# Row maxima turned by VectorE in 32x32 blocks, and value groups left undivided behind the third score tile

### What does this kernel compute?

```python
xn = _layernorm(x)
x = x + _L0_attn_ref(xn, ...) + _L0_ffn_ref(xn, ...)
# in the attention:
scores = jnp.einsum('bhqd,bhkd->bhqk', q, k) / math.sqrt(HD)
attn = jax.nn.softmax(scores, axis=-1)
out = jnp.einsum('bhqk,bhkd->bhqd', attn, v)
```

### What does the change do?

The maxima of a round are turned by VectorE (`transpose` of 128x32, four 32x32 blocks by themselves) into `negmax_turns`, three reductions after the cut is known; eight DMAs instead of two bring them to the query rows. The TensorE transposes, their turn in the ring of score banks, and ScalarE's copies are gone. The value group of a step is one pass over 512 queries instead of two over 256. In the steps with maxima it stands behind the third score tile and the first half of the second maximum tile; in the later steps behind the second score tile, or behind the third where it opens a new sum. The first score tiles on four banks wait for all maxima but the last.

```diff
@@ score_no
-    return GH * (NT * m + kt) + j + min(m, 2 * NG - 1) + (kt > 5 and m < 2 * NG - 1)
+    return GH * (NT * m + kt) + j
@@ sync: negmax_load
-                    sp.wait_ge(ring_read, turn_no(m) + 1)
+                sp.wait_ge(negmax_turned, m + 1)
                 for side in range(SIDES):
                     row = side * SIDE + KROWS
-                    sp.dma_start(q_words[row:row + 2, g, c, :, :],
-                                 negmax_rows[16 * side:16 * side + 16, :]).then_inc(negmax_in, 16)
+                    rows = q_words[row:row + 2, g, c, :, :].rearrange("a j (t b i) -> a (j t) b i", b=GH, i=STRIP)
+                    for b in range(GH):
+                        sp.dma_start(rows[:, :, b, :], negmax_turns[STRIP * b + 16 * side:STRIP * b + 16 * side + 16, :]).then_inc(negmax_in, 16)
@@ scalar
-            def negmax_copy(m):
-                e = turn_no(m)
-                act.wait_ge(ring_full, e + 1)
-                act.wait_ge(negmax_in, 32 * m)
-                nc.scalar.copy(negmax_rows[:, :], ps[0:32, ring_bank(e), 0:P]).then_inc(ring_read, 1)
@@ vector
+            def negmax_turn(m):
+                dve.wait_ge(negmax_split, m + 1)
+                if not isinstance(m, int) or m > 0:
+                    dve.wait_ge(negmax_in, 16 * NEGMAX_LOADS * m)
+                nc.vector.transpose(negmax_turns[:, :], negmax_parts[:, :]).then_inc(negmax_turned, 1)
...
             def half(m, c):
                 maxima(m + 1, 1 - c, range(OVER, 16))
                 dve.wait_ge(negmax_split, m + 1)
-                maxima(m + 2, c, range(OVER))
+                maxima(m + 2, c, range(3))
+                negmax_turn(m + 1)
+                maxima(m + 2, c, range(3, OVER))
@@ tensor
                 if e in (FIRST_WIDE, FIRST_WIDE + 1):
-                    pe.wait_ge(max_read, 2 * NG * 16)
+                    pe.wait_ge(max_read, 2 * NG * 16 - 1)
...
-            def negmax_turn_in_ring(m):
-                e = turn_no(m)
-                pe.wait_ge(negmax_split, m + 1)
-                pe.wait_ge(ring_read, ring_before(e))
-                pe.transpose(ps[:, ring_bank(e), 0:P], negmax_parts[:, :], ident).then_inc(ring_full, 1)
...
+            def weigh(m, kt):
+                g = m // 2
                 pe.wait_ge(ring_read, score_no(m, kt, GH - 1) + 1)
                 for j in range(GH):
+                    last = pe.matmul(ps[STRIP * j:STRIP * j + STRIP, ACC_BANKS[m], :], v_ones[:, g, kt, j, :], probs_of[(NT * m + kt) % 3][:, j, :],
+                                     start=(kt == 0), stop=(kt == NT - 1))
+                last.then_inc(probs_used, 1)
...
-                    for hf in range(2):
-                        score_tile(g, c, kt, 2 * hf)
-                        if paired:
-                            max_part(n + hf, 0)
-                        score_tile(g, c, kt, 2 * hf + 1)
-                        if paired:
-                            max_part(n + hf, 1)
-                        if kt == 2 and hf == 0 and 1 <= m < 2 * NG - 1:
-                            pe.wait_ge(acc_read, m)
-                        if before >= 0:
-                            weigh(before // NT, before % NT, hf)
-                        else:
-                            sgu_product(28 + 2 * step + hf)
-                    if kt == 5 and m + 1 < 2 * NG:
-                        negmax_turn_in_ring(m + 1)
+                    was_m, was_kt = (step - 2) // NT, (step - 2) % NT
+                    score_tile(g, c, kt, 0)
+                    if step < WIDE:
+                        max_part(n, 0)
+                    score_tile(g, c, kt, 1)
+                    if step < WIDE:
+                        max_part(n, 1)
+                    if step < 2:
+                        sgu_product(28 + 2 * step)
+                    elif step >= WIDE and was_kt > 0:
+                        weigh(was_m, was_kt)
+                    score_tile(g, c, kt, 2)
+                    if step < WIDE:
+                        max_part(n + 1, 0)
+                    if step >= 2 and (step < WIDE or was_kt == 0):
+                        if was_kt == 0 and was_m == 0:
+                            pe.wait_ge(gu_read, 2 * NT)
+                        elif was_kt == 0 and was_m < 2 * NG - 1:
+                            pe.wait_ge(acc_read, was_m)
+                        weigh(was_m, was_kt)
+                    score_tile(g, c, kt, 3)
+                    if step < WIDE:
+                        max_part(n + 1, 1)
+                    if step < 2:
+                        sgu_product(29 + 2 * step)
```

More of the change, by code:

```diff
@@ L65 @@
 STACK_LOADS = (8, 4)
+NEGMAX_LOADS = SIDES * GH
 WARM_UP = 16
@@ L79, in score_no @@
 def score_no(m, kt, j):
-    return GH * (NT * m + kt) + j + min(m, 2 * NG - 1) + (kt > 5 and m < 2 * NG - 1)
-def turn_no(m):
-    return score_no(m - 1, 5, GH - 1) + 1
+    return GH * (NT * m + kt) + j
 FIRST_WIDE = score_no(WIDE // NT, WIDE % NT, 0)
@@ L144, in build_kernel @@
         negmax = sb("negmax", [P, 2, SIDES, 8])
-        negmax_parts = sb("negmax_parts", [P, P])
-        negmax_rows = sb("negmax_rows", [2 * GH * 4, P])
+        negmax_parts = sb("negmax_parts", [P, STRIP])
+        negmax_turns = sb("negmax_turns", [P, STRIP])
         tile_exp_i = sb("tile_exp_i", [P, TILES], I32)
@@ L159, in build_kernel @@
         q_words, k_words = q_stack.bitcast(F32), k_stack.bitcast(F32)
-        cut = negmax_parts[:, 0:2 * GH * 4].rearrange("p (s a n) -> p s a n", s=SIDES, a=2)
-        cut_r = negmax_parts[:, 0:2 * GH * 4].bitcast(F32R).rearrange("p (s a n) -> p s a n", s=SIDES, a=2)
+        cut = negmax_parts[:, :].rearrange("p (s a n) -> p s a n", s=SIDES, a=2)
+        cut_r = negmax_parts[:, :].bitcast(F32R).rearrange("p (s a n) -> p s a n", s=SIDES, a=2)
         exp_w = words(0, E * WEXP).rearrange("p (e n) -> p e n", e=E)
@@ L266, in build_kernel @@
         split_step, negmax_split, negmax_turned = sem("split_step"), sem("negmax_split"), sem("negmax_turned")
-        negmax_copied, negmax_in = sem("negmax_copied"), sem("negmax_in")
+        negmax_in = sem("negmax_in")
         ring_full, ring_read, probs_used = sem("ring_full"), sem("ring_read"), sem("probs_used")
@@ L348, in negmax_load @@
             def negmax_load(m, g, c):
-                if m == 0:
-                    sp.wait_ge(negmax_copied, 1)
-                else:
-                    sp.wait_ge(ring_read, turn_no(m) + 1)
+                sp.wait_ge(negmax_turned, m + 1)
                 for side in range(SIDES):
                     row = side * SIDE + KROWS
-                    sp.dma_start(q_words[row:row + 2, g, c, :, :],
-                                 negmax_rows[16 * side:16 * side + 16, :]).then_inc(negmax_in, 16)
+                    rows = q_words[row:row + 2, g, c, :, :].rearrange("a j (t b i) -> a (j t) b i", b=GH, i=STRIP)
+                    for b in range(GH):
+                        sp.dma_start(rows[:, :, b, :], negmax_turns[STRIP * b + 16 * side:STRIP * b + 16 * side + 16, :]).then_inc(negmax_in, 16)
             def load_expert(e, loaded):
@@ L492, in _ @@
             high(1)
-            act.wait_ge(negmax_turned, 1)
-            nc.scalar.copy(negmax_rows[:, :], ps[0:32, 6, 0:P]).then_inc(negmax_copied, 1)
             shared_unit(5)
@@ L543, in _ @@
                         acc_copy(m - 1)
-                    if kt == 5 and m < 2 * NG - 1:
-                        negmax_copy(m + 1)
             def evacuate(i):
@@ L577, in _ @@
         def _(dve):
-            nc.vector.memset(negmax_parts[:, :], 0.0).then_inc(casts_ready, 1)
             nc.vector.memset(place[:, :, :, :].bitcast(F32), 0.0).then_inc(place_set, 1)
@@ L638, in negmax_cut @@
                 dve.wait_ge(max_read, 16 * (m + 1))
-                if m > 0:
-                    dve.wait_ge(negmax_turned, m)
                 nc.vector.tensor_copy(cut_r[:, :, 0, :], src).then_inc(split_step, 1)
@@ L670, in _ @@
             negmax_cut(0, 0)
+            negmax_turn(0)
             route(nc.vector.tensor_tensor(onehot, pick2, pickmax.unsqueeze(2).to_broadcast([P, NT, E]), ALU.is_equal))
@@ L717, in _ @@
             negmax_cut(1, 1)
+            negmax_turn(1)
             maxima(2, 0, range(OVER))
@@ L723, in _ @@
             maxima(2 * NG - 1, 1, range(OVER, 16))
+            negmax_turn(2 * NG - 1)
             def acc_copy(m):
@@ L921, in negmax_cut @@
                 pool.wait_ge(max_read, 16 * (m + 1))
-                pool.wait_ge(ring_full, turn_no(m - 1) + 1)
+                pool.wait_ge(negmax_turned, m)
                 nc.gpsimd.tensor_copy(cut_r[:, :, 0, :], src).then_inc(split_step, 1)
@@ L1052, in max_part @@
                     last.then_inc(max_scores, 1)
-            def negmax_turn(m, bank):
-                pe.wait_ge(negmax_split, m + 1)
-                pe.transpose(ps[:, bank, 0:P], negmax_parts[:, :], ident).then_inc(negmax_turned, 1)
             def max_pair(n):
@@ L1117, in _ @@
             pe.wait_ge(onehot_ready, 1)
```

(43 more changed lines are left out.)

### Where does the old version spend its time?

One profiled execution on the slowest core, in us unless ns is written; L12 is line 12 of the kernel. 1 busy time (PEld: TensorE's weight loads), 2 busy tenths in 40 slices (PEclk: granted clock), 3 DMA queues, 4 the chain that ended last, 5 costly groups with the idle time before them and its releaser, 6 DMA issues.

```text
span 354.7 us, 5892 instructions
## 1 busy us (share of the span) xinstructions
PE 338.1 (95%) x2076; PEld 170.1 (48%) x2077; DVE 218.3 (62%) x272; ACT 193.6 (55%) x362; POOL 107.2 (30%) x128
## 2 busy tenths in 40 slices
PE   6999998989999999999999989999999999999994
PEld 2564464443333333333333323336666666666783
DVE  6456599789999999999999960733612111121123
ACT  1474112467888888888888978891222222222200
POOL 7109954618752210606030050323500000000062
PEclk9999999999999999999999999999999999999999
DMA  7746517464370965000220004604111111101034
GB/s 225 249 146 164 106 58 228 126 148 83 91 212 17 423 273 181 4 2 2 72 109 3 3 0 190 272 2 148 36 38 48 41 54 36 59 30 44 15 106 146
DMA packets 18726, 37.14 MB, mean 105 GB/s; under 512 B 3301, under 2 KB 11109, under 8 KB 17541
## 3 DMA queue, kind: packets, MB, share of 16 engines
q1 hardware_dynamic: 14448, 30.03, 26.7%
q0 software_dynamic: 1264, 4.06, 3.8%
q10 hardware_dynamic: 2992, 2.75, 2.3%
HBM read 26.39 MB, written 10.22 MB: 103 GB/s over the span
## 4 chain that ended last, share of the span: by engine, by line
PE 55%; issue 24%; DVE 7%; POOL 5%; ACT 4%; DMA 3%; POOLq 0%; SPq 0%; DVEq 0%
PE ps L1150 21%; PE ps L1168 19%; PE ps L986 6%; DVE negmax L631 3%; ACT probs L522 2%; PE ps L1049 2%; POOL work L948 2%; POOL resid L941 1%; DMA work<-sorted_y,dest_i 1%; ACT resid L522 1%; PE ps L1243 1%; PE ps L1028 1%; PE ps L973 1%; DVE den L686 1%; DMA resid<-x 1%
## 5 line engine op out<-in xcount | busy, mean ns | idle before, releaser
L631 DVE TENSOR_REDUCE negmax<-ps 128x1 f32<-128x1024 f32 x128 | 153.6, 1222 | 21.0 <-PE ps L1049 20.6
L522 ACT ACTIVATE probs<-ps 128x512 f32<-128x512 f32 x172 | 92.9, 600 | 15.3 <-PE ps L1150 10.8
L1150 PE MATMUL ps<-stacks 50*128 50x512 f32 x256 | 93.5, 445 | 3.5 <-DVE negmax L631 1.3
L1049 PE MATMUL ps<-stacks 48*128 48x512 f32 x256 | 85.3, 445 | 0.0
L1150 PEld LDWEIGHTS ps<-stacks 50*128 50x128 f32 x256 | 38.5, 184 | 59.0 <-ACT probs L522 33.1
L1243 PE MATMUL ps<-arena,v_ones 128*128 x120 | 54.1, 593 | 0.0
L1168 PE MATMUL ps<-probs,v_ones 128*32 128x256 f32 (+1 forms) x640 | 53.2, 407 | 0.9 <-ACT work L534 0.7
L522 ACT ACTIVATE resid<-ps 128x512 f32<-128x512 f32 x84 | 45.8, 598 | 8.9 <-PE ps L1150 7.5
L747 DVE COPY v_ones<-ps 128x256 f32<-128x256 f32 x15 | 6.4, 425 | 66.7 <-PE ps L1219 66.7
L1049 PEld LDWEIGHTS ps<-stacks 48*128 48x128 f32 x256 | 35.5, 184 | 9.3 <-issue 4.5
L986 PE MATMUL ps<-work 128*128 128x512 f32 x64 | 33.5, 640 | 0.9 <-ACT probs L505 0.9
(11 more groups left out here) (137 smaller groups left out, 318.6 us busy)
## 6 DMA issues: line engine op xcount, KB each, us to landing
arena<-gate_up SPq DMA_DIRECT2D x8, 1024.0 KB, 7.0
arena<-down SPq DMA_DIRECT2D x8, 512.0 KB, 9.0
parts_k<-parts SPq DMA_DIRECT2D x8, 256.0 KB
parts_q<-parts SPq DMA_DIRECT2D x8, 256.0 KB
sorted_x<-den POOLq DMA_DIRECT2D x1, 1920.0 KB, 8.4
tile_x<-sorted_x SPq DMA_DIRECT2D x15, 128.0 KB, 2.0
sorted_y<-probs ACTq DMA_DIRECT2D x15, 128.0 KB, 1.7
stacks<-parts_k SPq DMA_DIRECT2D x6, 256.0 KB, 4.3
```

The lines of the kernel that those rows point to most:

```text
L522: nc.scalar.activation(probs_of[step % 3][:, j, :], ps[:, ring_bank(e), :], ACT.Exp, scale=HD ** -0.5).then_inc(ring_read, 1)
L631: nc.vector.tensor_reduce(negmax[:, c, side, 4 * jj + qt:4 * jj + qt + 1], ps[:, 2 + 2 * (i % 2):4 + 2 * (i % 2), :], AX.XY, ALU.max, nega ...
L1049: last = pe.matmul(ps[:, 2 + 2 * (n % 2) + kh, :], q_stack[rows, g, c, jj, qt * P:(qt + 1) * P], k_stack[rows, g, jj, kh * HALF:(kh + 1) * ...
L1150: pe.matmul(ps[:, ring_bank(e), :], k_stack[rows, g, j % SLOTS, kt * P:(kt + 1) * P], q_stack[rows, g, c, j % SLOTS, :], start=True, stop= ...
```

### What were the times without the change?

| what | value |
|---|---|
| time, median of 3 runs | 356.72 us (356.58 to 373.01) |
| profiled execution | 356.55 us |
| its span | 354.7 us |
| TensorE (PE) busy | 338.1 us, 95% of the span |
| VectorE (DVE) busy | 218.3 us, 62% |
| ScalarE (ACT) busy | 193.6 us, 55% |
| GpSimd (POOL) busy | 107.2 us, 30% |
| reductions to row maxima (L631), 128 | 153.6 us busy, mean 1222 ns |
| score matmuls (L1150), 256 | 93.5 us busy, mean 445 ns |
| matmuls for the maxima (L1049), 256 | 85.3 us busy, mean 445 ns |
| value matmuls (L1168) from `probs`, 640 | 53.2 us busy, mean 407 ns |

### Did it help?

New time over old: 1.1046, so slower.

The changed kernel takes 394.5 us (median of 4 runs, 393.45 to 395.45) against 357.06 us before (median of 4): a ratio of 1.1046, 95% interval 1.1021 to 1.1072. Left out of the ratios are slow runs, at a lower mean granted clock of TensorE wherever it is on record: twelve of nineteen of the kernel before (370.75 to 384.56 us) and one of 393.11 us with the first loads issued early; no trace shows where the clock fell in them. The two profiled spans, 354.7 and 393.6 us, differ by 38.9 us.

What follows compares the result with a forecast made beforehand. The prediction took a ring through the split maximum tile to bound the steps with maxima, at 3.26 us each: 356.7 + 35 - 6 = 386 us, 8 times in 10 between 376 and 393.

Steps and rivals of the forecast that it cites:

- the ring: Steps with maxima: split tile's second half, reduction, next first half, value group take 3.26 us against 2.54; 35 us more.
- the saved wait for the last maximum: Behind the steps with maxima: TensorE's wait of 1.35 us for the last maximum nearly goes.
- The last 13 steps: Steps behind step 50, without maxima: ScalarE limits at 2.02 us a step; thirteen steps give back about 5 us.
- The step that failed: Preparing maxima: VectorE's small transpose and SyncE's eight loads instead of two have three steps of time, off the path.
- The way to a time that is not slower: Steps with maxima: reduction releases its buffer before TensorE asks, only three score banks bind, 2.61 us a step; 354 us.

### Why was the prediction right about the ring and wrong about the first round?

The kernel was forecast at 386 us, 8 times in 10 between 376 and 393, and took 394.5. The main cause of the loss is the place of the undivided value group: it stands between the two halves of a double-buffered maximum tile, so that value group, second half, reduction and next first half form a ring of 3.27 us a step, where a step took 2.54. Steps 2 to 50, which carry maxima, are 33.84 us longer for it, of 38.9 in all. With the group moved by one score tile, between two maximum tiles, a step took 2.60 us and the kernel 367.3 us; with the reduction of the split tile cut to half its columns the step fell by 0.54 us, by as much as the reduction; with the step's other reduction cut in the same way it did not move (3.26 us).

- **The ring's size.** Forecast as 0.55 + 1.28 + 0.43 + 1.00 = 3.26 us, it measured 0.56 + 1.28 + 0.42 + 1.00 (the wait for the reduction to start, the reduction and its release, the pair before the value group, the group); the first and third were estimates from nearby rows. Its cost was put at 35 us and was 33.84, in which the saved wait for the last maximum, forecast at about 1 us, is already taken off.
- **The last 13 steps.** Forecast 5 us faster with ScalarE as the limit, measured 4.65, two steps in 4.08 us; with the value groups divided again these steps were back at 32.1 us, from 27.84. These terms together were forecast at 29 us and measured 29.0 (33.84 - 4.65 - 0.22).
- **The step that failed** is the sentence that VectorE's turn and the eight small loads have three steps of time and lie off the path. It put them at nothing. It holds for rounds 1 to 7, which are prepared while steps run: in the whole profile TensorE waited for these loads only once, in round 0. Round 0 has no steps ahead of it. There the eight issues took 5.39 us on SyncE, behind stores, instead of 1.36 for two; TensorE stood idle for 3.37 us instead of 0.72; and behind that gap its clock was granted at half (0.50), so that steps 0 and 1 took 13.23 us instead of 8.72. That is 2.65 and 4.51 us; with 2.77 more lost earlier, around a small matmul of the expert routing (the rank matmul) that waits behind VectorE's turn, 9.93 us stood ahead of step 2 that had no term in the sum. Hence 394.5 us and not 386.
- **What shows it.** With the first loads issued ahead of the stores and no other edit, the wait and the slow clock behind it were gone, step 2 started 6.4 us earlier and the kernel took 387.9 us. With VectorE's turn and its loads alone, the value groups divided as before, step 2 still started 8.6 us late and the kernel took 362.5 us.
- **The way to a time that is not slower**, three score banks as the only bound, at 2.61 us a step, was a true bound but not the one that came last here: it showed, at 2.60 us, as soon as the group stood between two maximum tiles.

Why the value group waits at all, though its inputs are two steps old: the Trainium skill says so on the page PSUM — Partial Sum Buffer, section Engine vs sequencer instructions: matmuls start and complete in program order, while a weight load may overlap matmuls that are under way. The trace agrees: the group starts at 183.78 us, 0.42 us behind the first half of a maximum tile that VectorE held back until 183.36.

What stays open: 3.6 us ahead of step 2 that the early loads did not bring back. In the changed kernel the rank matmul starts 1.38 us later than before (59.41 against 58.03), and the four shared-expert matmuls behind it took 3.73 us instead of 2.08, at a granted clock of 0.70 from 60 to 65 us. With the early loads they took 3.67 us, but 2.08 in the profile with the value group moved and in that with the turn alone, behind the same idle time of 2.71 us. So these 1.65 us did not come with every execution of that part of the program, and no run shows on what they depend.

### What carries over to other kernels?

When work is moved in an in-order engine's program, look which buffer is half written at the new place: everything that stands between the two halves of a double-buffered tile is added to the time until that tile can be read, released and written again. Walk that circle with durations from the trace; here that came within 0.01 us of the measured step, its parts within 0.01 us each. And price a change of the preparation in the first round by itself, where nothing runs that could hide it.

### What did the runs show of the hardware?

TensorE's clock fell to half behind the wait of 3.37 us for the first loads, and stayed there from about 77 to 93 us, with TensorE busy for 4.26 us and then 5.00 us of two stretches of 5 us at a granted clock of 0.50. In all five profiles with the loads behind the stores (waits of 3.28 to 4.28 us) it was granted at half behind the wait. Behind 4.21 us, in the run with the split tile's reduction halved, it was back after about 5 us (pairs of shared-expert matmuls took 2.09, 1.67 and then 1.25 us). Behind the idle time of 2.71 us at 59.4 us the four matmuls took 3.73 us in the changed kernel and 2.08 us with the turn alone, so the same gap did not always cost the clock. Where no wait between 70 and 90 us was over 0.93 us, in the profiles of the kernel before and of the early loads, it was full in that stretch (1.00). The Trainium skill, TensorE: Matmul & The Clock Gate, section What's actually happening, says that the default state is throttled and that activity releases it; that it falls behind a gap agrees; how long it stayed low here, these runs do not explain.

One SyncE issue of these loads took 0.61 us (median of 64, of 2 KB each), and one of the larger loads before took 0.62 us (median of 16): the number of loads, not their size, made the difference.

VectorE's transpose of 128x32 took 0.20 us, but the small operation behind it took 1.10 us where its like took 0.21 before: it now falls into the time of two GpSimd operations (56.81 to 59.29 us), where before it ran at 56.59 us, as one GpSimd operation ended and the next began. This was read off the two timelines, not tested.
